# TensorE on two slot tiles at a time, the router by tiles in the cross attention, the first low parts on VectorE

### What does this kernel compute?

```python
x = x + cross_attention(layernorm(x), ctx)        # x: 2 x 1024 x 512, ctx: 2 x 2048 x 384, E = 512
x = x + tree_attention(layernorm(x))

# tree_attention: three trees (k, v, q), each
def fff(x, node_w, node_b, w1, b1, w2, b2):       # 15 nodes, 16 leaves, 64 hidden
    cur = 0
    for _ in range(4):
        cur = 2 * cur + 1 + (x . node_w[cur] + node_b[cur] >= 0)
    leaf = cur - 15
    return relu(x @ w1[leaf] + b1[leaf]) @ w2[leaf] + b2[leaf]
# then softmax(q @ k.T / sqrt(512)) @ v
```

### What was edited?

Three parts. (1) The nodes' scores of each tile become sides at once, by a comparison with the negated bias (`nodes`), and GpSimd follows the paths of tile e-1 to one-hot leaves and adds up those of earlier tiles in the tail of the cross attention (`follow_paths`); the router's ranks are then two matmuls for each tree, and positions and leaves of tiles are made tree by tree. (2) For the first tree, the high parts of half of the second weights are copied by ScalarE ahead of the last tile's scores, and all low parts are made by VectorE (`first_w2_low`); before, GpSimd made three quarters of them. (3) In the leaf layers TensorE turns two slot tiles, then does the first layer of the two before and the second layer of the two before those (`pair`), with four buffers in place of two between the engines. The order of GpSimd's gathers is as before.

```diff
@@ VectorE, router @@
...
-            dve.wait_ge(w2_hi_ready, 2 * 4)
-            v.tensor_tensor(w2_lo[0][0:HID, 0:4, :], w2_raw[0][0:HID, 0:4, :], w2_hi[0][0:HID, 0:4, :].bitcast(F32),
-                            ALU.subtract).then_inc(w2_lo_ready, 4)
-
-            dve.wait_ge(ranks_filled, 1)
+            then(v.tensor_scalar(tile_row[:, :], iota_f[:, 0:HI_PAD], float(P), None, ALU.mult))
+
+
+            first_w2_low(0, 4)
+            first_w2_low(4, 4)
+
+            dve.wait_ge(ranks_filled, F)
...
+            positions(0)
             one_hots(0)
+            leaves_of(0)
             table(0)
...
+            positions(1)
             one_hots(1)
+            first_w2_low(8, 4)
+            first_w2_low(12, 4)
@@ GpSimd, after the cross attention @@
...
-            for l in range(4, LEAVES, 4):
-                pool.wait_ge(w2_hi_ready, 2 * (l + 4))
-                g.tensor_tensor(w2_lo[0][0:HID, l:l + 4, :], w2_raw[0][0:HID, l:l + 4, :],
-                                w2_hi[0][0:HID, l:l + 4, :].bitcast(F32), ALU.subtract).then_inc(w2_lo_ready, 4)
@@ GpSimd, tail of the cross attention @@
...
+            def follow_paths(e):
+
+                wait_apart(pool, nodes_ready, e + 1)
+                for k in range(4):
...
+                        g.tensor_tensor(wide[:, :, :, 1], reach[k - 1][:, :, :], own, ALU.mult).then_inc(path_step, 1)
...
+                        g.tensor_tensor(wide[:, :, :, 0], reach[k - 1][:, :, :], wide[:, :, :, 1], ALU.subtract
+                                        ).then_inc(path_step, 1)
...
+                g.tensor_tensor(earlier[:, :, ds(e * LEAVES + LEAVES, LEAVES)], earlier[:, :, ds(e * LEAVES, LEAVES)],
+                                onehot_h[:, :, ds(e * LEAVES, LEAVES)], ALU.add).then_inc(paths_ready, 1)
...
@@ TensorE, ranks @@
...
+                pe.matmul(bank(f)[:, 0:(NT + 1) * LEAVES], ones_h[:, :], earlier[:, f, :], start=True, stop=False)
+                pe.matmul(bank(f)[:, 0:(NT + 1) * LEAVES], before[:, :], onehot_h[:, f, :], start=False, stop=True
+                          ).then_inc(ranks_filled, 1)
@@ TensorE, leaf layers @@
...
-                    if not edge or m < SLOT_TILES:
-                        turn_rows(m, q)
-                    if not edge or 1 <= m <= SLOT_TILES:
-                        first_layer(m - 1, (q + 1) % 2)
...
-                    if not edge or 2 <= m:
-                        second_layer(m - 2, q % 2)
...
+                def pair(a, first):
+
+                    def stage(lag, work):
+                        for s in range(2):
+                            if not isinstance(a, int) or 0 <= a + s - lag < SLOT_TILES:
+                                work(a + (s - lag), (first + s - lag) % 4)
...
+                    stage(0, turn_rows)
+                    stage(2, first_layer)
...
+                    stage(4, second_layer)
+
+                def turn(i):
+                    pair(i * 4 + 4, n0 % 4)
+                    pair(i * 4 + 6, (n0 + 2) % 4)
+                    if f == F - 1:
+                        turn_keys(i)
```

More of the change, by code:

```diff
@@ L87, in build @@
         ident = sb("ident", [P, P])
-        node_scores = sb("node_scores", [P, NT, F * NODES])
+        onehot_h = sb("onehot_h", [P, F, (NT + 1) * LEAVES], F16)
+        earlier = sb("earlier", [P, F, (NT + 1) * LEAVES], F16)
+        before = sb("before", [P, P], F16)
+        ones_h = sb("ones_h", [P, P], F16)
+        iota_i = sb("iota_i", [P, P], I32)
+        iota_f = sb("iota_f", [P, P])
+        token_i = sb("token_i", [P, NT], I32)
+        token_f = sb("token_f", [P, NT])
         slot_index = sb("slot_index", [P, F * HI_PAD], I32)
@@ L114, in build @@
         node_bias = sb("node_bias", [P, F * NODES])
+        node_limit = sb("node_limit", [P, F * NODES])
+        right = sb("right", [P, F, NODES], F16)
+        reach = [sb(f"reach{k}", [P, F, 2 ** k], F16) for k in range(1, 4)]
         c_raw = [sb(f"c_raw{i}", [P, DC]) for i in range(4)]
@@ L194, in build @@
         x_slot = [sb(f"x_slot{i}", [P, D]) for i in range(4)]
[L195 to L199, removed]
+        x_slotT = [sb(f"x_slotT{i}", [P, D]) for i in range(4)]
+        w1_leaf = [sb(f"w1_leaf{i}", [P, W1]) for i in range(4)]
+        hidden_T = [sb(f"hidden_T{i}", [HID, P]) for i in range(4)]
+        hT = [sb(f"hT{i}", [P, P], F32R) for i in range(4)]
+        hT_one = [sb(f"hT_one{i}", [P, P], F32R) for i in range(4)]
         y_slot = [sb(f"y_slot{i}", [P, D]) for i in range(4)]
@@ L204, in build @@
         FT = F * NT
[L205 to L212, removed]
         n_leaf = sb("n_leaf", [P, F * LEAVES], I32)
-        n_tiles_i = sb("n_tiles_i", [P, F * LEAVES], I32)
+        n_rows_i = sb("n_rows_i", [P, F * LEAVES], I32)
         scan = [sb(f"scan{i}", [P, F, LEAVES]) for i in range(5)]
-        n_tiles = sb("n_tiles", [P, F, LEAVES])
         base = sb("base", [P, F, LEAVES])
@@ L354, in build @@
         route_step = sem("route_step")
-        onehots_ready = sem("onehots_ready")
+        limit_ready = sem("limit_ready")
+        path_step = sem("path_step")
+        paths_ready = sem("paths_ready")
+        ranks_read = sem("ranks_read")
         ranks_filled = sem("ranks_filled")
@@ L452, in walk, with after @@
         def walk(engine, step, n0, split_leaf=None, key_tile=None):
+            def after(m, leaf, turn, key):
+                if split_leaf and leaf is not None:
+                    split_leaf(leaf, turn)
+                if key_tile and key is not None:
+                    key_tile(key)
             def turn(i):
                 for k in range(4):
[L459 to L465, removed]
+                    m = i * 4 + (k + 4)
+                    step(m, (k + n0) % 4)
+                    after(m, i * 2 + k // 2 if k % 2 else None, i, i if k == 3 else None)
+            for m in range(4):
                 step(m, (m + n0) % 4)
-            turn(0)
-            with engine.Fori(1, TQ - 1) as i:
+            written_out = TURNS if WRITE_OUT and n0 == 0 else 1
+            for i in range(written_out):
                 turn(i)
-            for m in range(SLOT_TILES, SLOT_TILES + 2):
+            if written_out < TURNS:
+                with engine.Fori(written_out, TURNS) as i:
+                    turn(i)
+            for m in range(4 * TURNS + 4, SLOT_TILES + 4):
                 step(m, (m + n0) % 4)
[L472 to L475, removed]
+                leaf = m - 4 * TURNS - 4 + 2 * TURNS
+                after(m, leaf if leaf < LEAVES else None, leaf // 2, {SLOT_TILES: TURNS, SLOT_TILES + 3: TURNS + 1}.get(m))
+        TURNS = LEAVES // 2 - 2
+        WRITE_OUT = True
+        PATH_STEPS = 8
         W2_IN = 16
@@ L637, in first_w1, with first_b @@
                 sp.wait_ge(scored, NT)
+                sp.dma_start(w2_raw[0][0:HID], trees[0]["w2"].rearrange("l h n -> h l n")).then_inc(w2_first_in, 16)
                 for k in range(4):
                     rows_w1(0, k)
-            def first_w2():
-                sp.dma_start(w2_raw[0][0:HID], trees[0]["w2"].rearrange("l h n -> h l n")).then_inc(w2_first_in, 16)
+            def first_b():
                 sp.wait_ge(z_filled, NT)
@@ L943, in _ @@
             turn_b1(0)
-            pe.wait_ge(route_consts, 4)
-            W = (NT + 1) * LEAVES
-            pe.wait_ge(onehots_ready, 1)
+            pe.wait_ge(route_consts, 6)
+            pe.wait_ge(paths_ready, NT)
             for f in range(F):
[L951 to L956, removed]
+                pe.matmul(bank(f)[:, 0:(NT + 1) * LEAVES], ones_h[:, :], earlier[:, f, :], start=True, stop=False)
+                pe.matmul(bank(f)[:, 0:(NT + 1) * LEAVES], before[:, :], onehot_h[:, f, :], start=False, stop=True
+                          ).then_inc(ranks_filled, 1)
             pe.wait_ge(b1_placed, 1)
@@ L992, in first_layer @@
                     for k in range(KD):
-                        last = pe.matmul(pT[q][0:HID, 0:P], w1_leaf[q][:, k * HID:(k + 1) * HID],
+                        last = pe.matmul(pT[q % 2][0:HID, 0:P], w1_leaf[q][:, k * HID:(k + 1) * HID],
                                          x_slotT[q][:, k * P:(k + 1) * P], start=k == 0, stop=k == KD - 1)
@@ L1029, in turn_keys @@
                     keys_turned(t, pE)
-                walk(pe, step, n0, key_tile=turn_keys if f == F - 1 else None)
+                def pair(a, first):
[3 more added lines that the diff above has]
+                                work(a + (s - lag), (first + s - lag) % 4)
+                    edge = isinstance(a, int)
+                    if edge and a == SLOT_TILES + 1 and f + 1 < F:
+                        pe.wait_ge(tables_ready, F)
+                        turn_b1(f + 1)
+                    if f == 0 and edge and a in (0, 2):
+                        pe.wait_ge(ranks_read, min(a + 2, F))
+                    stage(0, turn_rows)
+                    stage(2, first_layer)
+                    if f == 0 and edge and a in (2, 4):
+                        find_slots(a // 2)
```

(157 more changed lines are left out.)

83 lines of the change are left out of this document (32 added, 51 removed).

### What does the profiler show before the change?

One profiled execution on the slowest core, in us unless ns is written; L12 is line 12 of the kernel. 1 busy time (PEld: TensorE's weight loads), 2 busy tenths in 40 slices (PEclk: granted clock), 3 DMA queues, 4 the chain that ended last, 5 costly groups with the idle time before them and its releaser, 6 DMA issues.

```text
span 988.4 us, 17512 instructions
## 1 busy us (share of the span) xinstructions
PE 888.2 (90%) x4901; PEld 737.8 (75%) x4902; DVE 579.7 (59%) x1234; ACT 365.1 (37%) x708; POOL 261.0 (26%) x294
## 2 busy tenths in 40 slices
PE   5889999999889999999722899999999599999998
PEld 4467999999778999998612676777777478888886
DVE  3874555555775544544388788788688334443332
ACT  2443222222342222222161577677566223322221
POOL 0440111112153111111173343444554232210000
PEclk8999999999999999999855899899999799999999
DMA  6431111111351111103501685795775333322211
GB/s 246 144 101 39 59 58 58 54 54 60 119 170 43 44 42 42 42 32 117 130 13 42 195 271 181 209 278 178 218 225 180 99 101 101 105 79 66 64 59 53
DMA packets 62891, 108.10 MB, mean 109 GB/s; under 512 B 10792, under 2 KB 27326, under 8 KB 62854
## 3 DMA queue, kind: packets, MB, share of 16 engines
q1 hardware_dynamic: 51574, 82.45, 25.6%
q0 software_dynamic: 11280, 25.20, 9.5%
HBM read 82.23 MB, written 36.96 MB: 121 GB/s over the span
## 4 chain that ended last, share of the span: by engine, by line
PE 79%; DVE 9%; issue 4%; DMA 3%; ACT 2%; POOL 1%; SPq 1%; ACTq 1%; DVEq 0%; POOLq 0%
PE pT L993 8%; PE pZ L422 7%; PE pZ L423 7%; PE pZ L424 7%; PE pS L422 7%; PE pS L424 7%; PE pS L423 7%; PE pS L985 4%; PE pS L1003 3%; PE pT L788 3%; PE pS L1004 2%; PE pE L841 1%; DVE c_norm L1414 1%; PE pT L1045 1%; PE pE L422 1%
## 5 line engine op out<-in xcount | busy, mean ns | idle before, releaser
L1917 POOL DMA_INDIRECT x_slot<-norm_rows,slot_index x93 | 94.3, 1014 | 119.9 <-PE pS L985 92.1
L993 PE MATMUL pT<-x_slotT,w_leaf 128*64 128x128 f32 x744 | 105.7, 287 | 2.9 <-ACT x_slotT L1246 2.9
L993 PEld LDWEIGHTS pT<-x_slotT,w_leaf 128*64 128x64 f32 x744 | 82.5, 141 | 19.3 <-issue 13.7
L422 PE MATMUL pZ<-ctx_hi,PT_hi 128*128 128x384 f32 x256 | 90.0, 351 | 0.0
L423 PE MATMUL pZ<-ctx_lo,PT_hi 128*128 128x384 f32 x256 | 86.8, 339 | 0.0
L424 PE MATMUL pZ<-ctx_hi,PT_lo 128*128 128x384 f32 x256 | 86.7, 339 | 0.0
L422 PE MATMUL pS<-ctxT_hi,q_hi 128*128 128x512 f32 x192 | 80.1, 417 | 1.3 <-DVE q_lo L1398 1.3
L424 PE MATMUL pS<-ctxT_hi,q_lo 128*128 128x512 f32 x192 | 76.1, 396 | 0.0
L423 PE MATMUL pS<-ctxT_lo,q_hi 128*128 128x512 f32 x192 | 76.0, 396 | 0.0
L1439 DVE TENSOR_TENSOR PT_lo<-pT,PT_hi 128x512 fp32r<-128x512 f32 x64 | 44.1, 691 | 50.0 <-ACT PT_hi L1138 49.9
L1138 ACT CAST PT_hi<-pT 128x512 fp32r<-128x512 f32 x64 | 37.3, 586 | 89.3 <-PE pT L788 89.3
(11 more groups left out here) (257 smaller groups left out, 2021.0 us busy)
## 6 DMA issues: line engine op xcount, KB each, us to landing
slot_rows<-y_slot SPq DMA_DIRECT2D x93, 256.0 KB
c_raw<-in_ctx_dram SPq DMA_DIRECT2D x80, 192.0 KB, 2.7
x_raw<-in_x_dram SPq DMA_DIRECT2D x16, 256.0 KB, 2.7
x_res<-in_x_dram SPq DMA_DIRECT2D x16, 256.0 KB, 2.8
mid_rows<-x_mid SPq DMA_DIRECT2D x16, 256.0 KB, 2.0
norm_rows<-x_norm SPq DMA_DIRECT2D x16, 256.0 KB, 2.0
mid_tile<-mid_rows SPq DMA_DIRECT2D x16, 256.0 KB, 2.7
out_dram<-out_tile SPq DMA_DIRECT2D x16, 256.0 KB, 2.0
```

Source lines behind the costliest of these rows:

```text
L422: pe.matmul(dst, left[0], right[0], start=first, stop=False)
L993: last = pe.matmul(pT[q][0:HID, 0:P], w1_leaf[q][:, k * HID:(k + 1) * HID], x_slotT[q][:, k * P:(k + 1) * P], start=k == 0, stop=k == KD - 1)
L1917: g.indirect_dma_start(out=x_slot[q][:, :], out_offset=None, in_=norm_rows, in_offset=bass.IndirectOffsetOnAxis(ap=slot_index[:, j + f * H ...
```

### What were the times without the change?

| what | value |
|---|---|
| median of three runs | 989.24 us (988.16 to 991.31) |
| profiled execution, its own time | 990.41 us |
| span of the profile | 988.4 us |
| busy share of the span: PE, DVE, ACT, POOL | 90%, 59%, 37%, 26% |
| PE busy, 480 to 500 us | 10.53 us, granted clock 0.64 |
| PE busy, 500 to 520 us | 2.44 us, granted clock 0.50 |
| PE busy, 520 to 540 us | 2.91 us, granted clock 0.50 |
| PE busy, 560 to 600 us | 38.90 us, granted clock 1.00 |
| chain that ended last: PE, DVE, issue, DMA | 79%, 9%, 4%, 3% |

### What did the forecast say?

It took VectorE's router chain to bound the stretch before the first turned tile and TensorE the leaf layers. Router -14, first two trees -4 and last tree +14 gave about -4 us: 985 us, range 968 to 999.

### Did it help?

Slower: a run takes 2.3% more time than it did.

The changed kernel takes 1010.61 us (median of 4 runs, 1006.85 to 1012.87) where the kernel before takes 988.70 us beside it (4 runs): the ratio is 1.0232, with a 95% interval of 1.0191 to 1.0272. It is slower by about 22 us, clear of the noise.

The account below looks back on a forecast made before the run.

Parts of the forecast that it names:

- 14 us won in the router: Between last node scores and first turned slot tile: that tile 18 us earlier, about 4 us of it going to other work.
- 4 us won in the first two trees: Leaf layers of the first two trees: doubled slack for copies gives back 4 us of small idles and half-clock stretches.
- 14 us lost in the last tree: Last tree: TensorE waits 2.4 to 5.7 us in each of five turns; less earlier waits and with shorter landings, 14 us.
- this ring: Last tree: slot gather queued behind key gathers, needed 4.7 us after turned keys, before about 8.9; landings 3.5 to 6.8 us.
- its way to the slower side: Last tree: landings stay 6.8 us and the clock falls in each wait; loses 25 us or more, ending about 997 us.
- about 4 to be paid back behind it: About 4 of the router's 18 us go to low parts and one-hots now ahead of the first hidden tiles.
- the 971 us which the prediction gave for hidden waits: Last tree: were TensorE's waits on gathered slot rows hidden, the kernel would take about 971 us.

### Why was the prediction wrong?

The prediction was 985 us: 14 us won in the router, 4 us won in the first two trees, and 14 us lost in the last tree. Measured were 1010.61 us, beside 988.70 us for the kernel before. In the profiled executions the router and the first two trees together won 3.2 us in place of 18, and the last tree lost 22.5 us in place of 14.

- **Main cause of the slower time: the last tree, 22.5 us longer (106.55 us in place of 84.09).** GpSimd issues its gathers in program order. Every fourth gather of slot rows stands behind a gather of key rows, which waits until TensorE has turned the key tile before, and a gather of value rows. The new order of TensorE's work turns the keys one slot tile later and turns two slot tiles before it multiplies either, so it wants those slot rows 5.1 us after the keys, where it was 9.5 us. In one round, read from the trace, they were there 8.3 us after the keys. With the key and value gathers moved behind one more slot tile, and nothing else changed, the kernel took 987.06 us, 23.5 us less, and its last tree 82.60 us. With the pairs alone undone the last tree took 87.50 us and the kernel 987.82 us: most of the loss takes both, the pairs and the old order of gathers.
- **The prediction named this ring and sized its waits rightly; what it left out of its sum is the clock.** It gave waits of 2.4 to 5.7 us in each of five turns and 14 us lost in all; the five waits measured 3.25, 2.69, 3.19, 3.35 and 2.31 us, 14.8 us. But the matmuls behind such a wait run slower: 16 first-layer matmuls took 3.68 us there and 1.96 us in the next pair, and the last tree's matmuls were busy for 79.44 us in place of 72.00. So the term of 14 us came out 8.5 us larger. The prediction had this only as its way to the slower side ("landings stay at 6.8 us and the clock falls in each of these waits"), which loses 25 us or more in the last tree. Most of that loss came, with a landing of 4.2 us in the round that was read: the excess is the clock's and not that of slow landings. The prediction put that way at only 997 us because it kept the 18 us won before the last tree.
- **The step that failed most is the term of the first two trees, "of the small idles and half-clock stretches of the first two trees I give back 4 us".** It held that pairs leave TensorE's work as it is and only double the slack for copies. From the first turned slot tile to the last tree the two trees took 166.96 us in place of 154.30, 12.7 us more. The router did win its part, 15.8 us up to the first turned tile, where the prediction had 18 and about 4 to be paid back behind it. Then TensorE waited 5.25 and 1.33 us at the end of the first tree and 4.53 and 1.30 us at the end of the second. Results now leave VectorE two steps later, and their stores release the loads of the next tree's weights, while the splits of the last leaves came one step earlier than before. So a split stood one step behind the result that releases its load, where it had stood four. With the splits of the last four leaves alone moved later the kernel took 996.65 us, 14 us less, and the router and the first two trees took 180.41 us in place of 191.04.
- **The sum, without the two faults.** With the gathers and the splits of the last four leaves both moved, the kernel took 973.45 us, 1.2% faster than before (interval of the ratio 0.9824 to 0.9938). That it lies near the 971 us which the prediction gave for hidden waits is in part chance, since the kernel before took 986.81 us beside it: the gain is about 12 us and not 18. In its profiled execution the router and the first two trees took 16.3 us less than before, 15.9 of it ahead of the first turned tile. So the router's gain was there. In the two trees 0.4 us are left (153.93 us in place of 154.30), which leaves the term of 4 us open, since no run takes it apart from the low parts that the prediction also charged there. Two distances, from a turned key to a gather and from a stored result to a weight's load, cost 35 to 37 us between them.

### What carries over to other kernels?

Where an engine's order of work is changed, each producer that feeds it in program order has to be walked again: the distance that counts is from what releases a gather or load to the step that wants it, in steps of the *new* order. A deeper pipeline needs the later steps of every engine moved with it, at the ends of loops above all, where they are written out by hand. And a wait that TensorE meets once a round can cost more than its length: here 15.8 us of added waits came with 7.4 us of slower matmuls.

### What did the runs show of the hardware?

- A small operation on GpSimd stood still while VectorE subtracted two tiles in SBUF. In the changed kernel's router the step of 12 elements at 497.16 us took 2.13 us, and the one after it 2.14 us, each beside one of VectorE's two subtractions (4.50 us together), where the steps of 6 elements just before and of 24 elements just after took 0.20 to 0.23 us. The section "Who interferes with whom" of the Trainium skill's page "SBUF — State Buffer" states that GpSimd and VectorE share a pair of ports, that a VectorE instruction with two inputs in SBUF contends for it with a GpSimd instruction that reads SBUF, and that the order of issue decides which of the two blocks. These durations agree. That part of the router's chain is, by an estimate from these steps, about 4 us longer than it would be without; no run here moved the subtractions away.
- In the kernel before it was the other way round: three short operations on VectorE lasted 4.39, 4.52 and 6.33 us beside three subtractions on GpSimd and the fills of buffers right behind them. In the changed kernel the two of them that are casts take 0.22 and 0.17 us.
- How much the clock fell: with the five waits of 2.3 to 3.4 us in the last tree, the granted clock was 0.84 over that tree; with five of 0.2 to 1.6 us, where TensorE took single slot tiles, it was 0.93, and 0.93 too with the key gathers moved.
